# Running the experts image by image, with routing and outputs between their tiles

### What is the reference?

```python
x = x + conv_block(ln_channels(x))   # 4 dynamic dilated branches, concat, 1x1 projection, group norm, relu
t = tokens(x)                        # [2 * 9216, 256]
n = ln_tokens(t)
# _moe(n): 8 experts, top 2
logits = n @ router_w.T
rw, re = top_k(softmax(logits), 2); rw = rw / rw.sum(-1)
out = n
for e in range(8):
    h = gelu(n @ w1[e] + b1[e])
    out = out + combine[:, e:e+1] * (h @ w2[e] + b2[e])
x = pixels(t + out)
```

### What was edited?

- The experts of each image are a stream of their own: 80 tiles per image (PIX * TOP // S + E), 160 in all instead of 152. The tokens' rows go to separate regions of HBM for each image.
- The routing of image 1 runs between the expert tiles of image 0, on a schedule of ticks (four per tile, a routing step every 3.5 ticks from tick 12). The outputs of image 0 run between the tiles of image 1, one group of 384 tokens every third tile from tile 87. The outputs of image 1 follow at the end, as before; six of their 24 groups, instead of 28 of 48, have their residual loaded early.
- The routing of image 0 starts earlier in the convolution of image 1, and its tables are made there.
- The weights of the experts are split into high and low parts during the convolution of image 0 and stored in HBM. When the convolution of image 1 is done they are loaded whole.
- Per tile, ScalarE copies the high part of the first weights and VectorE the low part. The copy of the first bias per tile gives way to a table made once per image, and the copy of the destinations is dropped.
- The loops of the stages after the convolution, which were loops on the chip, are unrolled.

```diff
-ETILES = TOKENS * TOP // S + E
+ETILES = PIX * TOP // S + E
+STREAM = IMAGES * ETILES
-EARLY = 28
+EARLY = 6
...
+        expert_ticks = [4 * 3 + (7 * k_ + 1) // 2 for k_ in range(SLOTS)]
...
+        OUT_FIRST = ETILES + 7
+        GATE_AT = 20
...
# TensorE
+            for n in range(STREAM):
+                first_product(n)
+                routing(1, 4 * n)
+                if n + 2 < STREAM:
+                    turn_in(n + 2)
+                routing(1, 4 * n + 1)
+                g = out_group_at(n - 2)
+                if g == 0:
+                    pe.wait_ge(r_kept, slots_before(2, 0))
+                if g is not None:
+                    turn_out(g)
+                if n == 1:
+                    pe.wait_ge(w_loaded_2, 16)
+                if n:
+                    second_product(n - 1)
+                routing(1, 4 * n + 2)
+                routing(1, 4 * n + 3)
+            second_product(STREAM - 1)
+            for g in range(GROUPS_OUT, 2 * GROUPS_OUT):
+                turn_out(g)
...
# ScalarE
+            act.wait_ge(proj_done, 4 * IMAGES * STEPS)
+            act.dma_start(w1[:].rearrange("p e z c -> p (e z c)").bitcast(F32), w_dram[0].rearrange("p e z c -> p (e z c)")).then_inc(w_loaded_1, 16)
...
+            def weights_hi(n):
+
+                u = n % 2
+                r, i = divmod(n, ETILES)
+                e = act.value_load(etable[r][0:1, 0, i:i + 1], min_val=0, max_val=E - 1)
+                after(act, e_first, n - 1)
+                act.activation(w1_now[:, u:u + 1, 0].rearrange("p u c f -> p u (c f)"), w1[:, ds(e, 1), 0], ACT.Copy).then_inc(w_hi_ready, 1)
...
+            for n in range(STREAM):
+                if n in (0, ETILES):
+                    act.wait_ge(b1_steps, 5 * (n // ETILES + 1))
+                hidden(n)
+                if n == 1:
+                    relu_block(BLOCKS)
+                if n == 2:
+                    load_block(BLOCKS + RY)
+                routing(1, 4 * n)
+                routing(1, 4 * n + 1)
+                if n + 2 < STREAM:
+                    input_hi(n + 2)
+                routing(1, 4 * n + 2)
+                if n + 2 == ETILES:
+                    act.wait_ge(tabled, IMAGES * TABLE_ALL)
+                if n + 2 < STREAM:
+                    weights_hi(n + 2)
+                routing(1, 4 * n + 3)
...
# VectorE
-                dve.tensor_copy(b1_now[:, u:u + 1], b1[:, ds(e, 1)])
-                dve.tensor_copy(w1_now[:, u:u + 1].rearrange("p u a c f -> p u (a c f)"),
-                                w1[:, ds(e, 1)].rearrange("p e a c -> p e (a c)")).then_inc(w_ready, 1)
...
+                dve.tensor_copy(w1_now[:, u:u + 1, 1].rearrange("p u c f -> p u (c f)"), w1[:, ds(e, 1), 1]).then_inc(w_ready, 1)
...
+            for n in range(STREAM):
+                hidden_lo(n)
+                if n == 2:
+                    add_block(BLOCKS)
+                routing(1, 4 * n)
+                if n + 2 < STREAM:
+                    input_lo(n + 2)
+                routing(1, 4 * n + 1)
+                if n + 2 < STREAM:
+                    weights(n + 2)
+                routing(1, 4 * n + 2)
+                if n:
+                    output(n - 1)
+                routing(1, 4 * n + 3)
```

`routing(r, u)` on each engine does what of image r's routing falls on tick u. On ScalarE that is the relu of a block, the copy of a transposed tile from PSUM, a square root per pair of groups, and for each tile the residual and the normalised rows:

```diff
+            def routing(r, u):
+
+                plan = plans[r]
...
+                k = plan.slot.get(u - 1)
+                if k is not None:
+                    keep_slot(r, k)
+                k = plan.slot.get(u - 2)
+                if k is not None and k % BT == 0 and k // BT + 1 < BLOCKS:
+                    relu_block(r * BLOCKS + k // BT + 1)
+                p = plan.pair_end.get(u - 4)
+                if p is not None:
+                    deviate(r * CPAIRS + p)
+                for i in range(TP):
+                    p = plan.pair_end.get(u - 6 - 2 * i)
+                    if p is not None:
+                        residual(r * CPAIRS + p, i)
+                    p = plan.pair_end.get(u - 7 - 2 * i)
+                    if p is not None:
+                        norm_tile(r * CPAIRS + p, i)
```

More of the change, by code:

```diff
@@ L52 @@
 PAIRS = IMAGES * CPAIRS
-KEPT = 6
 TILES = TOKENS // 128
@@ L306, in build @@
[L306 to L319, removed]
+            stats = sbuf(r1, "stats", [128, 2, 4, 6])
@@ L334, in build @@
         with ExitStack() as r1:
[L335 to L339, removed]
+            with ExitStack() as r2:
+                ps_t = psum(r2, "ps_t", [128, 2, CC, 512])
+            with ExitStack() as r2:
+                psum(r2, "routing", [128, 512])
+                ps_g = psum(r2, "ps_g", [128, 2, 256])
+            psum(r1, "first_banks", [128, 2, 512])
             ps_x = psum(r1, "ps_x", [128, 2, CC, S])
@@ L537, in build @@
-        pair_ranks = {slot_ticks[TP * p + RANK_AT]: p for p in range(CPAIRS)}
+            conv_ticks += [unit(s_) + first]
+            if kind(s_) == 3:
+                conv_ticks += [unit(s_) + 5]
         step_of_tick = [s_ for s_ in range(STEPS) for n_ in range(CC * parts(s_))]
-        def due(m, s, n, table, later=0):
-            return table.get(unit(s) + n - later) if m == 1 else None
-        def slot_step(k):
-            return step_of_tick[slot_ticks[k]]
-        def ranked_in(k):
-            return (k - RANK_AT) // TP if k >= RANK_AT and (k - RANK_AT) % TP == 0 and k < RANK_AT + ITILES else None
@@ L552, in slots_before, with __init__, kept, placed @@
-        def slots_before(k):
-            return sum(i < ITILES or ranked_in(i) is not None for i in range(k))
+        expert_ticks = [4 * 3 + (7 * k_ + 1) // 2 for k_ in range(SLOTS)]
+        class Schedule:
+            def __init__(self, ticks):
+                self.ticks = ticks[:SLOTS]
+                self.slot = {u: k for k, u in enumerate(self.ticks)}
+                self.pair_end = {self.ticks[TP * p + TP - 1]: p for p in range(CPAIRS)}
+                self.pair_rank = {self.ticks[TP * p + RANK_AT]: p for p in range(CPAIRS)}
+            def kept(self, p, h):
+                return self.ticks[TP * p + TP - 1] + 6 + 2 * (h * TT + TT - 1)
+            def placed(self, p):
+                return max(self.ticks[TP * p + RANK_AT] + 4, self.ticks[TP * p + TP - 1] + 17)
@@ new lines, in build, with slots_before @@
+        plans = (Schedule(conv_ticks), Schedule(expert_ticks))
+        def ranked_in(k):
+            return (k - RANK_AT) // TP if k >= RANK_AT and (k - RANK_AT) % TP == 0 else None
+        def slots_before(r, k):
+            return r * SLOTS_KEPT + sum(i < ITILES or ranked_in(i) is not None for i in range(k))
+        SLOTS_KEPT = sum(i < ITILES or ranked_in(i) is not None for i in range(SLOTS))
+        ALL_PAIRS, ALL_BLOCKS = IMAGES * CPAIRS, IMAGES * BLOCKS
+        TABLE_ENDS, TABLE_ALL = 1, 21
@@ L556, in halves, with split_step, early, out_loads @@
+        def split_step(i):
+            return 4 + 6 * i
+        def early(g):
+            return GROUPS_OUT <= g < GROUPS_OUT + EARLY
+        def out_loads(g):
+            return 16 * sum(1 if early(k) else 2 for k in range(g % OB, g + 1, OB))
+        OUT_FIRST = ETILES + 7
+        GATE_AT = 20
+        def out_group_at(n):
+            g = (n - OUT_FIRST) // 3
+            return g if n >= OUT_FIRST and (n - OUT_FIRST) % 3 == 0 and g < GROUPS_OUT else None
         def halves(s):
@@ L731, in _ @@
                         load_patches(s)
+                    if not m:
+                        for i in range(8):
+                            if s == split_step(i) - 3:
+                                load_weights(i)
+                            if s == split_step(i) + 2:
+                                store_weights(i)
+                        if 20 <= s < 20 + 2 * IMAGES * E and s % 2 == 0:
+                            fill_rest((s - 20) // 2)
                     behind = s - UNITS1 - 18
@@ L734, in _ @@
                         store_rows_of(behind // 12, behind % 12 // 2)
-                for n in range((STEPS - UNITS1 - 18 + 1) // 2, 24):
-                    store_rows_of(n // 6, n % 6)
-                while m and kept < 2 * CPAIRS:
+                if not m:
+                    for n in range((STEPS - UNITS1 - 18 + 1) // 2, 24):
+                        store_rows_of(n // 6, n % 6)
+                    sp.wait_ge(ws_stored, 16 * 8)
+                    leave(sp)
+            while kept < 2 * CPAIRS:
+                store_residual(kept)
+                kept += 1
@@ new lines, in _, with fill_ends @@
+            for n in range((STEPS - UNITS1 - 18 + 1) // 2, 18):
+                store_rows_of(n // 6, n % 6)
+            def fill_ends(r):
+                sp.wait_ge(tabled, r * TABLE_ALL + TABLE_ENDS)
+                for e in range(E):
+                    first = r * XBLOCK + e * CAP
+                    end = sp.value_load(region_end[0:1, r, e:e + 1], min_val=first, max_val=first + PIX)
+                    sp.dma_start(xs_dram[ds(end, S)], a["k_fill"][r, e]).then_inc(filled, 16)
+                sp.wait_ge(filled, 16 * E * (IMAGES + r + 1))
```

(199 more changed lines are left out.)

1292 lines of the change are left out of this document (482 added, 810 removed).

### What did one profiled run look like?

How to read it: one execution, slowest core, us unless ns; L and a number is a source line. 1 busy time by engine, 2 the same in 40 slices (tenths; PEclk the granted TensorE clock), 3 DMA queues, 4 the chain that set the end, 5 groups by cost and what they waited for, 6 DMA issues and landing times.

```text
span 2533.0 us, 60421 instructions
## 1 busy us (share of the span) xinstructions
PE 2009.6 (79%) x20124; PEld 1900.7 (75%) x20125; DVE 1638.4 (65%) x4385; ACT 1255.1 (50%) x2704; POOL 1088.3 (43%) x1444
## 2 busy tenths in 40 slices
PE   5997999999799798788788736453599999999343
PEld 5897999998699697778678635443499899999232
DVE  4586666665677575556466545455588788888665
ACT  4675443333477554445344324332377777776122
POOL 3575213222376513443444422567455566566000
PEclk9998999999899898878788765555799999999555
DMA  4332555665433366556666566544566555544899
GB/s 140 110 92 63 175 154 140 176 167 153 118 102 99 93 188 169 167 167 190 186 187 189 155 231 213 184 165 145 172 202 201 177 153 155 152 152 138 315 363 353
DMA packets 334949, 433.67 MB, mean 171 GB/s; under 512 B 87469, under 2 KB 260141, under 8 KB 333805
## 3 DMA queue, kind: packets, MB, share of 16 engines
q1 hardware_dynamic: 260816, 293.58, 39.5%
q0 software_dynamic: 41024, 97.10, 11.0%
q10 hardware_dynamic: 32913, 40.34, 4.9%
HBM read 277.12 MB, written 159.94 MB: 173 GB/s over the span
## 4 chain that ended last, share of the span: by engine, by line
PE 45%; DMA 13%; issue 12%; ACT 7%; DVE 7%; another core or an unknown queue 7%; POOL 4%; SPq 3%; DVEq 2%; ACTq 0%; POOLq 0%
PE ps_y L420 16%; PE ps_a L420 6%; PE ps_o L1030 6%; DMA out<-o_out 6%; PE ps L420 4%; PE ps_b L967 4%; DMA expert_out<-e_out,dest 4%; POOL taps L2212 2%; POOL expert_out L2302 2%; PE ps_tok L861 1%; PE ps_a L905 1%; PE ps_o L1017 1%; DMA e_x<-expert_in 1%; DVE cat_lo L1733 1%
## 5 line engine op out<-in xcount | busy, mean ns | idle before, releaser
L420 PE MATMUL ps_y<-cat_hi,wp 128*128 128x288 f32 x2048 | 502.6, 320 | 15.9 <-issue 14.5
L2258 POOL DMA_DIRECT2D patches<-rows_scratch x348 | 194.5, 601 | 604.3 <-PE ps_o L1017 406.5
L2302 POOL DMA_INDIRECT expert_out<-e_out,dest x304 | 318.9, 1049 | 237.4 <-issue 125.7
L420 PEld LDWEIGHTS ps_y<-cat_hi,wp 128*128 128x128 f32 x2048 | 368.2, 202 | 18.3 <-issue 17.1
L420 PE MATMUL ps_y<-cat_lo,wp 128*128 128x288 f32 x1024 | 316.8, 309 | 8.8 <-issue 8.8
L2212 POOL TENSOR_TENSOR taps<-taps,g_rows 96x108 f32<-96x108 f32 (+3 forms) x440 | 252.8, 600 | 157.9 <-ACT g_rows L1286 154.0
L1733 DVE SCALAR_TENSOR_TENSOR cat_lo<-ps_o,cat_hi 128x288 fp32r<-128x288 f32 (+1 forms) x576 | 228.0, 420 | 135.8 <-ACT cat_hi L1377 82.4
L1371 ACT ACTIVATE bands<-ps_b 112x288 f16<-112x288 f32 (+4 forms) x256 | 104.9, 410 | 409.6 <-PE ps_b L967 325.4
L1725 DVE SCALAR_TENSOR_TENSOR bands<-ps_b,bands 112x288 f16<-112x288 f32 (+4 forms) x256 | 116.6, 455 | 258.5 <-ACT bands L1371 222.7
L1377 ACT ACTIVATE cat_hi<-ps_o 128x288 fp32r<-128x288 f32 (+1 forms) x576 | 212.9, 384 | 139.0 <-remote 74.7
L420 PE MATMUL ps<-e_hi,w_now 128*128 128x256 f32 x1216 | 242.4, 282 | 0.9 <-issue 0.6
(11 more groups left out here) (241 smaller groups left out, 4766.3 us busy)
## 6 DMA issues: line engine op xcount, KB each, us to landing
e_x<-expert_in SPq DMA_DIRECT2D x152, 260.0 KB
o_y<-expert_out SPq DMA_DIRECT2D x48, 768.0 KB, 6.7
patches<-rows_scratch SPq DMA_DIRECT2D x160, 192.0 KB
patches<-rows_scratch SPq DMA_DIRECT2D x256, 108.0 KB
patches<-rows_scratch SPq DMA_DIRECT2D x192, 112.0 KB
x_in<-in_x SPq DMA_DIRECT2D x48, 384.0 KB, 3.7
rows_scratch<-rows_st SPq DMA_DIRECT2D x48, 384.0 KB, 4.3
y_scratch<-y_acc SPq DMA_DIRECT2D x48, 384.0 KB
```

What stands on the lines that cost most here:

```text
L420: mm = eng.matmul(out, lhs[p], rhs[q], start=start and n == 0, stop=stop and n == 2)
L2258: pool.dma_start(patch_target(s, n), patch_source(m, s, n)).then_inc(patch_pooled[s % RING], 16)
L2302: pool.indirect_dma_start(out=ys_dram, out_offset=bass.IndirectOffsetOnAxis(ap=at, axis=0), in_=e_out[:, u, j], in_offset=None).then_inc(e ...
```

### How long did it take before?

| | us |
|---|---|
| median of three runs | 2530.62 |
| the profiled execution | 2534.89 |
| span of its trace | 2533.0 |

### What did the forecast say?

The prediction took ScalarE to bound image 0's tiles and TensorE image 1's: 1480 (before the start) + 30 (start) + 450 (image 0's tiles) + 320 (image 1's) + 15 (drain) + 98 (tail) = 2393 us, range 2325 to 2455.

### What happened to the run time?

The edit cost 4.2% of the run time.

The changed kernel takes 2638.07 us, the median of ten runs (2627.45 to 2644.97), against 2531.20 us before in the same series. The ratio is 1.042 with a 95% interval of 1.0399 to 1.044: slower by 4.2%.

The account below looks back on a forecast made before the run.

Parts of the forecast that it names:

- ScalarE would take over as the limit: Image 0's tiles: ScalarE bounds them, 6 us in 67 tiles and 3.7 us in the other 13, about 450 us.
- The sum of work: Image 0's tiles with image 1's routing: 80 x 2.65 + 190, about 400 us of pure ScalarE work.
- the 5.5 us forecast: Image 0's tiles: ScalarE's pure work near 5.5 us each in the 67 tiles that take most of it.
- half a microsecond for waits: Image 0's tiles: with waits between ScalarE and VectorE, 6 us taken instead of near 5.5 us in 67 tiles.
- About 320 us were forecast: Image 1's tiles: TensorE leads again, 80 x 3.59 us plus 144 transposes, about 320 us.
- The 3.59 us per tile: Expert stage before the change, bound by TensorE: 545 us over 152 tiles, 3.59 us per tile.
- their end as unchanged, at about 1480 us: Convolutions: the sum starts from 1480 us, with no added time for them.
- 30 us were forecast from 1480 us on: Start of the expert stage: about 30 us after 1480, for the loads of the weights.
- The end was forecast at 113 us: After the tiles: drain 15 us, then a tail of 24 output groups at 358 GB/s, about 98 us.
- 15 us for the drain: Between the last tiles and the tail of outputs: the drain takes 15 us.
- The way to a slower kernel that I named: All 160 tiles: waits idle TensorE, clock stays near 0.5, about 7 us per tile, 2743 us; chance of slower 0.04.
- VectorE's room: VectorE, 378.47 us over the same tiles, has room once half the weights copy is gone.

### Why was the prediction wrong?

The prediction was 2393 us; the profiled span was 2633 us, 240 us more. By stage: the convolutions +43 us, the start +11, image 0's tiles +156, image 1's +38, the end -8.

**What fell above all was one step: that in image 0's tiles ScalarE would take over as the limit, at 6 us per tile, about 450 us in all.** The tiles and the routing between them took 606 us, 8.2 us per tile where the routing is dense. The main cause of the slower kernel is this placing of image 1's routing between the tiles of image 0. With the whole routing moved ahead of the first tile and all else left as changed, a tile fell to 3.58 us and the kernel from 1.042 to 1.020 times the time before, about 55 us, half of the loss. The interleaved routing cost about 320 us, more than the 248 us that it takes alone. The change bought the 281 us of the stage that it removed with a dearer one. The other half of the loss lies in the later convolutions and in the tiles themselves, eight more of them and slower ones of image 1, less what the shorter end gave back.

**The sum of work was right; what it was a limit of was wrong.** ScalarE was busy 313.61 of 500 us in those tiles, 5.1 us per tile of 8.2, near the 5.5 us forecast. With the stores of the residual three tiles later and the relu and the residual add one tile earlier, which took away TensorE's two largest waits there, ScalarE's residual and normalised rows were cut to an eighth of their columns with every wait kept. That is 27 us less work in 500 us, and the kernel took 1.032 against 1.0329 of the time before. So the work did not set the pace. I had added the engines' busy times and allowed half a microsecond for waits; the waits were 3 us.

**What sets the pace instead is shown in part.** The engines hand image 1's tiles of 128 tokens to each other, through one PSUM buffer and three SBUF buffers, in queues where the routing's steps stand between the steps of the experts. TensorE waited 84.6 of 500 us for VectorE's residual add and 44.9 us for rows whose loads stood behind stores in SyncE's queue. With the stores put later alone, the wait for rows went, the time did not move (1.0421), and the wait for the add grew to 126.6 us. With the add put a tile earlier alone it moved to 1.0393, and the wait for rows grew to 73.3 us. With both it was 1.0329. With GpSimd's scatters put closer together on top of that, it went back to 1.0411. That each relief mostly returns at another hand-over is what a ring of such waits would do. After the two edits the longest waits left on ScalarE (61.8 and 41.4 us) and one on VectorE (36.7 us) end, by the semaphore events of the trace, with TensorE's products, and not with a scatter that frees a buffer. TensorE itself was busy 354.43 of those 500 us. What it waited for each time is open, as some of its records are missing there, and so is the one hand-over that binds.

**Image 1's tiles.** About 320 us were forecast from TensorE's work with a few transposes added; they took about 358 us, 4.48 us each, TensorE busy 283.89 of 330 us. The 3.59 us per tile was read from rough ends of the stage; by the activations it was 3.53 us, so that term was not too small. By subtraction the outputs of image 0 cost 76 us between the tiles, and the end became 89 us shorter, almost nothing net. The forecast saw the saving and left out most of the price. No run took the outputs out of these tiles, so this price is argued, not shown.

**The convolutions.** I took their end as unchanged, at about 1480 us. It came 37.5 us later. The split of the weights, counted as free, put eight waiting stores into the queue that also loads the patches. With those stores one step later the convolution of image 0 ended 18 us earlier, both convolutions 23 us earlier, and the kernel took 1.033 of the time before. That is the second cause, and it is shown; of the rest of the delay nothing was tried. Nor was a kernel with both the later stores and the routing ahead of the tiles.

**The start and the end.** 30 us were forecast from 1480 us on for loading the weights; from the last add it was 41.3 us. The chain of waits shows one item there:

```profile
1524.42 28.19 DMA y_scratch<-y_acc
```

The stores of image 1's last rows, started by SyncE and GpSimd, run beside 8 MB of weights, which ScalarE started; the 16 DMA engines were busy 0.88 of the time at 319 GB/s from 1523 to 1565 us. The Trainium skill, DMA: Bandwidth & Descriptors, section "Issuing engines are not separate DMA queues", says that DMAs started by ScalarE, SyncE or GpSimd run on the same 16 engines and interleave. The trace agrees. The end was forecast at 113 us, of which 15 us for the drain rested on no row, and took 105.3 us.

**The way to a slower kernel that I named did not happen.** It was a granted clock near 0.5 through all tiles; the clock was 0.78 in image 0's and 0.94 in image 1's. In image 0's tiles the matmuls of the first product took 322 ns instead of 282. An estimate from that, 14% of the 3.44 us that TensorE was busy per tile before, is 0.5 us of the 4.7 us by which a tile grew. By that the clock was a small part.

**The halving of the copy** was counted on for VectorE's room. With VectorE copying both parts again and all else as changed, the kernel took 1.0391 of the time before: it is not where the time went.

### What carries over to other kernels?

Work put between the steps of a pipeline is not hidden because every engine has idle time in the sum; count, for each hand-over, how far the consumer's place in its queue lies behind the producer's. More slack at two such places, one tile and three, gave back only about 23 us here; whether buffers of its own for the guest work and slack on every engine would have saved the interleaving was not tried. Test the placing before the work: running the guest stage alone, next to the host stage alone, gives the figure that the interleaving has to beat (here 248 and 287 us, against 606). And look for stores that wait for a compute engine ahead of loads in the same queue. In the convolution of image 0, one step of delay for eight such stores was worth 23 us; between image 0's tiles, moving them alone was worth nothing, because another wait took over.

### What did the runs show of the hardware?

Unrolling the tiles showed neither gain nor loss: 3.58 us per tile unrolled without routing, 3.53 us in the loop on the chip, where TensorE was busy 437.61 of 450 us; the copies per tile changed with it. The Trainium skill, Runtime: NRT & Kernel Launch, section "Instruction fetch mechanics", gives the stall at a taken branch whose target is not among the instructions already fetched as one reason to unroll. This case shows no such stall that reached the pace of the loop's tiles. What went with the loop is most of ScalarE's table loads, 75 of 1283 ns for 152 tiles; after the change they come with the routing's square roots and with two exponentials of the gates:

```profile
L1471 ACT ACT_TABLE_LOAD x15 | 19.2, 1283 | 3.6 <-PE ps L417 3.3
L1258 ACT ACT_TABLE_LOAD x12 | 15.4, 1283 | 0.2
...
L1486 ACT ACT_TABLE_LOAD x2 | 2.6, 1283 | 0.0
```

TensorE was granted 0.50 of its clock, the lower of its two levels (1.2 of 2.4 GHz), all through the lone routing from 1550 to 1775 us, in which it was busy 97.69 of 225 us, and 0.78 on average in image 0's tiles with the routing between them, busy 327.56 of 500. The routing's transposes took 444 ns each alone and 327 ns between the tiles. So interleaving did lift their clock, and it did not help.
